# Summing the four samples of a pixel on VectorE before the transpose, in a spectral convolution with sampled attention

**Trace summary.** How to read it: one execution, slowest core, us unless ns; L and a number is a source line. 1 busy time by engine, 2 the same in 40 slices (tenths; PEclk the granted TensorE clock), 3 DMA queues, 4 the chain that set the end, 5 groups by cost and what they waited for, 6 DMA issues and landing times.

```text
span 27395.4 us, 234538 instructions
## 1 busy us (share of the span) xinstructions
PE 13597.0 (50%) x74886; PEld 12850.0 (47%) x74886; DVE 7387.3 (27%) x14578; ACT 1884.8 (7%) x5491; POOL 16678.6 (61%) x16388
## 2 busy tenths in 40 slices
PE   9455464544645445454554545545455454543333
PEld 8454354544535445354454534545355453543333
DVE  2222322223222222223222222222322223222222
ACT  1000010000100001000000000000010000100000
POOL 0566666655666566656666666665666666666666
PEclk8666666566665666666666666666666666666666
DMA  7343332433324333243333533334333343322222
GB/s 174 91 86 85 94 112 75 84 85 95 110 73 87 86 96 107 76 85 87 103 100 77 89 85 101 95 77 85 89 104 95 78 86 88 106 80 54 54 54 53
DMA packets 2122967, 2425.95 MB, mean 89 GB/s; under 512 B 1368592, under 2 KB 1368592, under 8 KB 2122384
## 3 DMA queue, kind: packets, MB, share of 16 engines
q1 hardware_dynamic: 1426064, 940.34, 16.7%
q0 software_dynamic: 524288, 1074.79, 15.3%
q10 hardware_dynamic: 172032, 402.69, 3.9%
HBM read 1879.67 MB, written 536.87 MB: 88 GB/s over the span
## 4 chain that ended last, share of the span: by engine, by line
another core or an unknown queue 38%; PE 23%; issue 22%; DVE 11%; POOL 1%; ACT 1%; DVEq 1%; ACTq 0%; DMA 0%; POOLq 0%
PE ps_y L572 11%; PE ps_b L480 6%; PE ps_b L535 4%; DVE score L793 2%; DVE prod L789 2%; PE ps_qo L563 2%; DVE prod L795 1%; POOL rows L425 1%; DVE bn L670 1%; DVE xg L801 1%; DVE x1o L697 1%; ACT kvs L863 1%; ACT attn L965 0%; PE ps_b L467 0%
## 5 line engine op out<-in xcount | busy, mean ns | idle before, releaser
L425 POOL DMA_INDIRECT rows<-kv_rows,idx x16384 | 16678.4, 1018 | 10694.4 <-issue 9930.2
L572 PE MATMUL ps_y<-cst,prod 128*64 128x128 f32 x32768 | 5973.4, 365 | 7782.1 <-DVE prod L795 5199.7
L572 PEld LDWEIGHTS ps_y<-cst,prod 128*64 128x64 f32 x32768 | 5675.1, 196 | 8005.3 <-issue 5127.0
L801 DVE TENSOR_TENSOR xg<-ps_y,xg 64x512 f32<-64x512 f32 x1024 | 1088.1, 1063 | 6686.0 <-remote 5390.3
L480 PE MATMUL ps_b<-xds,wm 128*64 128x2 f32 x16384 | 1969.6, 244 | 1778.1 <-issue 1775.5
L480 PEld LDWEIGHTS ps_b<-xds,wm 128*64 128x64 f32 x16384 | 1937.3, 201 | 1850.5 <-issue 1830.4
L563 PE MATMUL ps_qo<-wqo,xg 65*128 65x72 f32 x8192 | 2185.9, 411 | 1165.8 <-issue 1156.1
L563 PEld LDWEIGHTS ps_qo<-wqo,xg 65*128 65x128 f32 x8192 | 2057.3, 326 | 1328.1 <-issue 1321.7
L795 DVE TENSOR_TENSOR prod<-rows,attn 128x1024 f32<-128x1024 f32 x1024 | 1256.0, 1227 | 4443.8 <-ACT attn L965 3058.6
L535 PE MATMUL ps_b<-wkv,xd 65*128 65x128 f32 x8192 | 2105.6, 420 | 669.4 <-issue 663.9
L535 PEld LDWEIGHTS ps_b<-wkv,xd 65*128 65x128 f32 x8192 | 1975.8, 328 | 737.2 <-issue 735.3
(11 more groups left out here) (73 smaller groups left out, 3785.3 us busy)
## 6 DMA issues: line engine op xcount, KB each, us to landing
xa<-in_x SPq DMA_DIRECT2D x512, 512.0 KB
wm<-in_L_conv_weights SPq DMA_DIRECT2D x256, 1024.0 KB
kv_rows<-kvs ACTq DMA_DIRECT2D x256, 1024.0 KB
rows<-kv_rows,idx POOLq DMA_INDIRECT x16384
x<-x1o ACTq DMA_DIRECT2D x256, 512.0 KB
xg<-x SPq DMA_DIRECT2D x1024, 128.0 KB
xd<-x SPq DMA_DIRECT2D x256, 512.0 KB
out_x<-xg SPq DMA_DIRECT2D x1024, 128.0 KB
```

What stands on the lines that cost most here:

```text
L425: nc.gpsimd.indirect_dma_start(out=rows[:, u % RR, k, :], out_offset=None, in_=tab[par], in_offset=bass.IndirectOffsetOnAxis(ap=idx[:, u % ...
L572: last = mm_(ps_y[0:C, P * j:P * (j + 1)], pv[:, R * j + r, :], ident, start=(r == 0), stop=(r == R - 1))
L801: v_.tensor_tensor(x1_px, ps_y[0:C, :].rearrange("c (j p) -> c j p", j=J), x1_px, op=ALU.add)\
```

**Timings so far.**

| what | value |
|---|---|
| time, median of 3 runs | 21711.12 us (21701.64 to 21713.94) |
| span of the profiled execution | 27395.4 us |
| PE, matmul | 13597.0 us busy, 50% |
| PE, weight load | 12850.0 us, 47% |
| DVE | 7387.3 us, 27% |
| ACT | 1884.8 us, 7% |
| POOL | 16678.6 us, 61% |

**Computes.**

```python
Q, K, V = conv1x1(x, Wq, bq), conv1x1(x, Wk, bk), conv1x1(x, Wv, bv)
off = conv1x1(Q, Wo, bo).reshape(B, R, 2, H, W)
rx = clip(gx + off[:, :, 0], 0, W - 1).astype(int32)
ry = clip(gy + off[:, :, 1], 0, H - 1).astype(int32)
flat = (ry * W + rx).reshape(B, 1, R * H * W)
Kg, Vg = take_along_axis(K, flat), take_along_axis(V, flat)   # B, C, R, H, W
attn = sigmoid(einsum('bchw,bcrhw->brhw', Q, Kg) / sqrt(C))
out = einsum('brhw,bcrhw->bchw', attn, Vg)
x = x + out
```

**Change tried.** The products of attention and V are still made by VectorE. The sum over the four samples of a pixel is now a VectorE reduction into a new tile `ysum` (128 x 4 x 64), and TensorE only transposes its four 128 x 64 blocks: 4 transposes per group in place of 16 accumulating matmuls. The gathers' wait for a free buffer is bound to the products, as before, under another name. TensorE waits for the sum.

```diff
+        ysum = sb("ysum", [P, J, C])
...
-        pv_ready = sem("pv_ready")
+        pv_done = sem("pv_done")
+        y_summed = sem("y_summed")
...
-                at_least(pool, pv_ready, used)
+                at_least(pool, pv_done, used)
...
             def finish(G, u):
 
-                pe.wait_ge(pv_ready, G + 1)
-                at_least(pe, out_ready, G)
+                summed, written = value(pe, G + 1), value(pe, G)
+                lead(pe)
+                pe.wait_ge(y_summed, summed)
+                at_least(pe, out_ready, written)
                 for j in range(J):
-                    for r in range(R):
-                        last = mm_(ps_y[0:C, P * j:P * (j + 1)], pv[:, R * j + r, :], ident,
-                                   start=(r == 0), stop=(r == R - 1))
+                    last = nc.tensor.transpose(ps_y[0:C, P * j:P * (j + 1)], ysum[:, j, :], ident)
                 last.then_inc(y_ready, 1)
...
                 v_.tensor_tensor(pv[:, :, :], rows[:, v, :, C:KV],
-                                 attn[:, :].unsqueeze(2).broadcast_to([P, NG, C]), op=ALU.mult).then_inc(pv_ready, 1)
+                                 attn[:, :].unsqueeze(2).broadcast_to([P, NG, C]), op=ALU.mult).then_inc(pv_done, 1)
+                dve.wait_ge(pv_done, G + 1)
+                v_.tensor_reduce(ysum[:, :, :], pv[:, :, :].rearrange("p (j r) c -> p j c r", j=J), axis=AX.X, op=ALU.add)\
+                    .then_inc(y_summed, 1)
```

**Outcome.** About level: a run takes 0.18% more time than it did.

The changed kernel takes 21744.05 us (median of 17 runs, 21733.84 to 21761.65) against 21705.57 us for the kernel before (median of 17 runs beside them). The ratio is 1.0018, with a 95% interval of 1.0011 to 1.0024: 38 us longer, 0.04 us for each of the 1,024 groups of pixels.

The account below looks back on a forecast made before the run. GpSimd's gathers bound the kernel: 20316 us after a 764.2 us start make 21080 of 21711 us, the remaining 630 being longer gathers, seams and tail. With 0 to 40 us added, it predicted 21715 us, between 21630 and 21840.

Parts of the forecast that it names:

- The bound: GpSimd's issuing of gathers: 16384 of them, 0.94 us each with 0.30 us ahead, 20316 us, limits the kernel.
- the first wait: At the kernel's start: the first gather begins only after 764.2 us.
- 4.4 by a quarter of the matmuls staying: TensorE's sum and transpose: 5.8 us per group falls to 1.5, so 4.4 us per group go.
- The path behind the last gather: Work following a group's gathers: 3 us shorter, showing only once, at the end.
- the most likely class: Whole kernel's time: within 0.2% of the kernel before, chance 0.58.
- The point: Whole kernel's predicted time: 21715 us.
- The new sum: VectorE's added reduction of 1024 elements per partition: about 1.22 us, by the reduction at L793.
- The forecast's own row: Timeline before the change: the gather beginning while reduction L793 runs takes 0.94 us, unstretched; in two-operand L795, 1.15.
- The index steps: On VectorE: shifted by about one gather's period, meeting gathers alike; slower side, 0.21 us stretch per group, 215 us.
- the change works beside that bound: TensorE and VectorE: a group lasts some 20.4 us by the gathers, and both engines have room in it.
- VectorE's hold: VectorE instructions stretching GpSimd's gathers: what may reach the bound; a further reduction costs 0 to 0.04 us per group.
- the new sum's hold: Gathers beside VectorE's added reduction: stretched by 0 to 0.04 us per group, 0 to 40 us in all.

**Why the prediction came out right, and where it did not see the cause.**

**The bound was right.** The forecast took GpSimd's issue of 16,384 gathers for the limit and saw TensorE's and VectorE's work beside it. In the changed kernel's profile the first wait, the gathers and their fixed gaps make 21727.6 of 21740.6 us. TensorE lost 4.8 us per group (5978.0 to 1057.7 us in all, in two profiles from one chip), where the forecast had 4.4 by a quarter of the matmuls staying; the profile has 32 matmul records per group before and 4 after, an eighth. The time did not fall. The path behind the last gather got 3.1 us shorter (15.7 to 12.5 us), as forecast. The time, 21744 us, lies in the range of 21630 to 21840, and 38 us, 0.18%, above the kernel before lies in the most likely class, within 0.2%. The point, 21715, was 29 us low.

**The new sum was mis-sized, and harmless to the gathers beside it.** It was put at 1.22 us, by the score's sum over as many elements, and took 1.88. That sum reads its elements in order; the new one steps 64 floats from element to element, and 1884 less 1220 ns over 1,024 elements is 0.65 ns more for each. (The Trainium skill, "Vector Engine (DVE) Microarchitecture Reference", section 5.2, has an operand that hops 4 KiB at every element cost about 0.65 of a cycle more per element, measured there with another operation; at the page's 0.96 GHz that is an estimated 0.68 ns, and the trace is close to it.) A gather that begins while the new sum has 0.8 us left takes 0.94 us, in the mean over 1,023 of them 0.944: no stretch, as forecast. The forecast's own row could not tell: its gather began when the score's sum had 0.07 us left, and with 0.1 us left a multiply of two operands stretches nothing either (0.946 us in the mean). A gather that begins earlier inside a multiply of two operands is held until the multiply is nearly over. (The Trainium skill, "GPSIMD Engine Reference", section 1, says that GpSimd shares its SBUF interfaces with VectorE and contends with instructions that have two SBUF inputs; the trace agrees, 1.18 against 0.94 us.) With the sixteen matmuls put back and the sum kept, the ratio to the kernel before was 0.9999 (0.9990 to 1.0008): the wide sum does not cost 38 us by itself.

**The index steps went the other way.** The forecast had them meet the gathers as before, or stretch them more. They stretched them by 18 us in the kernel before and by nothing in the changed one: the sum moves them by 1.9 us, one and a half of the gathers' periods of 1.25 us and not about one. With the sum put behind them they stretched the gathers by 18 us again.

**The step that failed is "the change works beside that bound", with VectorE's hold as the only way to reach it from the new work.** The main cause of the extra time is the multiply of Q and K, which the change did not touch. A gather's stretch is what it takes beyond its undisturbed 0.944 us. On one chip, of two profiles 28 us apart, the gathers that meet that multiply are stretched by 184 us in the kernel before and by 246 us in the changed one, 62 us more. The index steps gave 18 us of it back, the multiply of the attention and V 5, and in all the gathers are stretched by 25 us more (464 and 489). That the 38 us lie inside the 0 to 40 us that the forecast allowed for the new sum's hold is luck: that hold cost nothing, and the 38 us are the rest of larger terms of both signs that it did not have. The multiply starts when its group's last gather lands, and where its start falls in the 1.25 us period of the gathers decides how long the next gather is held. The change moved the other transfers. The groups of a sample fall into four quarters, by the work for the next sample that is put in between: row transform, mixing, planes, and the K, V table. With TensorE's part 4.8 us shorter and VectorE's 1.9 us longer, the mixing weights are asked for 15.8 us (median) after the multiply and no longer 18.1, the planes at 16.1 and no longer 17.2. Among the last gathers of a group such loads delay its landing: the multiply begins 2.6 us after the last gather's start in the last sample, where they are absent, and a mean of 5.80 us after it in the mixing quarter (3.64 before). The mixing quarters alone are 32 us longer, 4617 us over the seven samples in place of 4585.

**That the place of a load sets this stretch was shown, not only read.** With the plane load alone held back by some 6 us, until the last gathers had landed, the multiply of its quarter began 2.62 and no longer 3.32 us after the last gather's start, its stretch there went from 90 to 3 us, and the kernel took 21625 us against 21728 for the changed kernel and 21702 for the kernel before. With the mixing weights' load alone held back, the mixing quarters went from 4617 to 4573 us, and the kernel came to 0.9994 of the kernel before (0.9985 to 1.0003), where the changed kernel on that chip had 1.0013; half of the multiply's stretch there stayed, most likely since the next load fell into the gap. And the two halves of the change don't add up: the transposes without the sum, with three of the four samples left out of the output, gave a ratio of 0.9981, the sum with the matmuls 0.9999, both together 1.0018. A fixed cost on either engine could not do that; a matter of where transfers fall can. TensorE's lower granted clock is not the cost either: the transposes without the sum ran at the same 0.51 as the changed kernel (0.65 before) and were faster than the kernel before.

**What stays open.** Which transfer's shift made the mixing quarters 32 us longer is argued and not shown. Two thirds of their added stretch (21 of 33 us) lie in groups that ask for no weights, and with the sum put behind the index steps, on another chip, they took 4612 us although the weights were asked for at 17.5 us, nearly as late as in the kernel before. Which transfer sets the landing in the quarter of the K, V table (its stores, its loads or the group's own) was not separated either; the multiply's stretch grew by 18 us there, and the quarter's length hardly moved.

**What to carry to other kernels.**

When one engine issues work at a fixed rate and sets the time, ask of a change on the other engines not what it saves but which transfers it moves and what those delay. The price or the gain sits in a multiply or a landing that the diff doesn't name, so compare the bounding engine's own instructions, by what runs beside them, before and after. Here 103 us, 0.47% of the changed kernel's time, were to be had by holding one load back until the last gathers of a group had landed, over twice the 38 us that the rewrite of the sum moved.

**What the runs showed of the hardware that was not expected.**

- A gather that begins while a two-operand VectorE multiply has 0.37 us left takes 0.24 us more, with 0.67 us left 0.54 more (1.48 us in all): it waits until the multiply is nearly over. One already 0.1 us under way when the multiply begins is not stretched. The new sum, with one input, stretches none of the 1,023 gathers that begin with 0.8 us of it left (0.944 us in the mean).
- The stepped sum takes 1884 ns against 1220 ns for the ordered one, over the same 128 x 1024 floats.
- TensorE's granted clock fell with its work: 0.62 to 0.67 in the quarters of the kernel before, where its matmuls were busy for 60% of the span, 0.50 to 0.51 in those of the changed one, where they were for 40%; 0.50 is the lower level of 1.2 GHz. Of the passes that stayed, the K, V table's took 424 ns in the mean before and 439 after, but those of the row transform 297 before and 415 after.
- One load held back by some 6 us in a cycle of 20 us changed the whole time by 103 us, without any engine's work being changed.
